# Tokens 4 p + j of a tile on partition p, 2 KB pieces for x, output and returned rows, and the sum of the two choices on VectorE

**Profile.** The page is one execution under the profiler, slowest core; times in us unless marked ns, Lnnn a source line. Parts: engine busy times, 40 slices in busy tenths (PEclk is TensorE's granted clock), DMA queues, the critical chain, the costliest instruction groups (busy, mean ns, idle before and its releaser), DMA issues. The chain is left out here.

```text
span 955.7 us, 16201 instructions
## 1 busy us (share of the span) xinstructions
PE 778.2 (81%) x4687; PEld 580.3 (61%) x4687; DVE 617.3 (65%) x2346; ACT 345.0 (36%) x711; POOL 600.0 (63%) x869
## 2 busy tenths in 40 slices
PE   3889989989899898889888621999999999999500
PEld 1456777657766775667567621677777777777400
DVE  1888998898989989888988623343344333443156
ACT  2433444543453345334532220433333433343100
POOL 5334668887787778778877666155555555555544
PEclk9989999999999899999998655899999999999855
DMA  5894000000000000000000001232222322221098
GB/s 139 333 416 154 1 10 21 18 15 18 20 18 15 17 18 20 12 21 15 24 13 21 24 23 59 79 88 71 83 70 78 82 82 85 79 68 54 27 271 256
DMA packets 75509, 69.69 MB, mean 73 GB/s; under 512 B 8878, under 2 KB 67105, under 8 KB 74418
## 3 DMA queue, kind: packets, MB, share of 16 engines
q1 hardware_dynamic: 57778, 47.69, 15.7%
q0 software_dynamic: 9216, 17.07, 5.5%
q10 hardware_dynamic: 8448, 4.20, 1.5%
HBM read 28.48 MB, written 42.53 MB: 74 GB/s over the span
## 5 line engine op out<-in xcount | busy, mean ns | idle before, releaser
L505 POOL DMA_INDIRECT back<-yo,dest x160 | 156.3, 977 | 59.3 <-issue 59.3
L633 ACT ACTIVATE hid<-bank,b_now 128x512 f32<-128x512 f32 x160 | 109.8, 687 | 178.9 <-PE bank L840 178.4
L848 PEld LDWEIGHTS bank<-w2s,hid 128*128 128x128 f32 x1280 | 149.1, 192 | 18.7 <-issue 18.7
L492 POOL DMA_INDIRECT sent<-pay,slot x128 | 133.7, 1045 | 36.1 <-issue 34.6
L736 PE MATMUL scores<-R,K 128*128 128x128 f32 x896 | 138.4, 303 | 18.1 <-issue 10.8
L736 PEld LDWEIGHTS scores<-R,K 128*128 128x128 f32 x896 | 124.4, 211 | 45.3 <-issue 31.4
L848 PE MATMUL bank<-w2s,hid 128*128 128x128 f32 x1280 | 149.2, 275 | 0.0
L840 PE MATMUL bank<-gotT,w1s 128*128 128x512 f32 x320 | 146.2, 600 | 0.1
L1116 DVE TENSOR_TENSOR yo<-bank,b_rep 128x512 f32<-128x512 f32 x40 | 27.7, 692 | 174.9 <-PE bank L848 169.5
L449 POOL TENSOR_TENSOR K<-K,total 128x256 f32<-128x256 f32 x96 | 73.8, 769 | 59.1 <-PE scores L736 58.9
L995 DVE TENSOR_TENSOR R<-R,total 64x256 f32<-64x256 f32 x192 | 86.9, 453 | 20.6 <-PE scores L736 19.0
(11 more groups left out here) (185 smaller groups left out, 1444.8 us busy)
## 6 DMA issues: line engine op xcount, KB each, us to landing
sent<-hid SPq DMA_DIRECT2D x8, 1320.0 KB, 18.8
got<-sent SPq DMA_DIRECT2D x40, 264.0 KB, 2.8
back<-hid SPq DMA_DIRECT2D x8, 1024.0 KB, 19.8
hid<-back SPq DMA_DIRECT2D x32, 256.0 KB, 4.7
x_all<-in_attn_query_dram SPq DMA_DIRECT2D x16, 256.0 KB, 2.6
out_dram<-x_all ACTq DMA_DIRECT2D x16, 256.0 KB, 4.7
back<-yo,dest POOLq DMA_INDIRECT x160
w1s<-in_ffn_w_dram SPq DMA_DIRECT2D x8, 256.0 KB, 2.8
```

The costliest lines, as they stand in the source:

```text
L492: g.indirect_dma_start(out=sent[:, :], out_offset=bass.IndirectOffsetOnAxis(ap=slot[:, q, k:k + 1], axis=0), in_=pay[:, q, k // TOPK, :], ...
L505: g.indirect_dma_start(out=back[:, :], out_offset=bass.IndirectOffsetOnAxis(ap=dest[:, i % FT, j:j + 1], axis=0), in_=yo[:, q, j, :], in_o ...
L633: a.activation(hid[:, i % 2, f, :], bank[f][:, :], ACT.Gelu_apprx_tanh, bias=b1_now[:, half, f:f + 1]).then_inc(S["gelu_ready"], 1)
L848: last = m.matmul(bank[4 + q][:, j * C:(j + 1) * C], hid[:, q, f, j * P:(j + 1) * P], w2s[:, buf, f, :], start=(f == 0), stop=(f == FB - 1))
```

**Timings so far.**

| | before |
|---|---|
| median time of 3 runs (952.08 to 958.47) | 952.36 us |
| the profiled execution's own time | 957.42 us |
| its span | 955.7 us |
| TensorE / VectorE / GpSimd / ScalarE busy | 778.2 / 617.3 / 600.0 / 345.0 us |
| TensorE busy / VectorE busy, 190 to 286 us | 85.35 / 84.61 us of 96 |
| first load of `back` issued | 907.46 us |
| last VectorE operation begins | 952.11 us |
| moved after 900 us | 12.62 MB |
| load of 256 KB from `back`, median to landing | 4.7 us |
| store of 256 KB, median to landing | 4.7 us |

**Computes.**

```python
# time mix, per sequence, token after token
kv = kt[..., :, None] * vt[..., None, :]
y = einsum('bhi,bhij->bhj', rt, S + u[None, :, :, None] * kv)
S = wt[..., :, None] * S + kv
...
# experts: top 2 of 8 by router logits, places given in the order of the tokens,
# rows beyond an expert's room dropped
x = x + gate_a * time_mix(modulate(norm(x)))
x = x + gate_b * (g1 * expert_e1(h) + g2 * expert_e2(h))
```

**Patch.** A tile's partition p holds tokens 4 p + j in place of 128 j + p, so that one partition's part of x and of the output is 2 KB contiguous in DRAM (before, four pieces of 512 B). `back` is laid out per tile as p, choice, j, so that one DMA reads both choices of a tile, 4 KB contiguous in DRAM per partition. Row numbers of tokens, the second choice's offset and the count of earlier tokens change with it. The recurrence still needs the tokens in order: ScalarE's two passes on turned tiles reorder the columns. In the last stage the sum is VectorE's, two tiles at a time.

```diff
--- before.py
+++ after.py
@@ -102,8 +102,8 @@
     RETURN_BUFS = FB
     assert C == P and T == 2 * TILE and H * HEAD == P and CAP % TILE == 0 and 2 ** LEVELS == P
 
-    x_rows = x.rearrange("b t c -> (b t) c").rearrange("(n j p) c -> n p j c", p=P, j=SUB)
-    out_rows = out.rearrange("b t c -> (b t) c").rearrange("(n j p) c -> n p j c", p=P, j=SUB)
+    x_rows = x.rearrange("b t c -> (b t) c").rearrange("(n p j) c -> n p j c", p=P, j=SUB)
+    out_rows = out.rearrange("b t c -> (b t) c").rearrange("(n p j) c -> n p j c", p=P, j=SUB)
 
     sent = nc.dram_tensor("sent", (E * CAP, ROW), F32).ap()
 
@@ -126,6 +126,7 @@
         upper_f = sb("upper_f", [P, P])
         upper = sb("upper", [P, P], BF16)
         ones = sb("ones", [P, P], BF16)
+        ident_b = sb("ident_b", [P, P], BF16)
         head_of = sb("head_of", [P, H])
         zero_col = sb("zero_col", [P, 1])
         spare = sb("spare", [P, 20])
@@ -362,14 +363,13 @@
 
             for p in range(2):
                 sp.wait_ge(outs[p], 16 * SUB * E * FT // 2)
-            by_choice = back.rearrange("(k n j p) c -> k n p j c", k=TOPK, p=P, j=SUB)
+            by_token = back.rearrange("(n p k j) c -> n p k (j c)", p=P, k=TOPK, j=SUB)
 
             def load_back(group, i):
                 t = group * RETURN_BUFS + i
 
                 until(sp, S["fin_ready"], t - RETURN_BUFS + 1)
-                for k in range(TOPK):
-                    sp.dma_start(returned(k, i), by_choice[k][bass.ds(t, 1)].rearrange("a p j c -> p (a j) c")).then_inc(y_in[i], 16)
+                sp.dma_start(hid[:, :, i, :], by_token[bass.ds(t, 1)].rearrange("a p k r -> p (a k) r")).then_inc(y_in[i], 16)
 
             for i in range(RETURN_BUFS):
                 load_back(0, i)
@@ -404,7 +404,7 @@
 
             def rest_of_constants():
                 g.iota(expert_i[:, :], [[1, E]], base=0, channel_multiplier=0)
-                g.iota(token_i[:, :], [[P, TILES * SUB]], base=0, channel_multiplier=1)
+                g.iota(token_i[:, :], [[TOPK * TILE, TILES], [1, SUB]], base=0, channel_multiplier=TOPK * SUB)
                 g.iota(step_i[:, :], [[0, 1]], base=0, channel_multiplier=1)
                 g.iota(place, [[0, H * SUB], [1, P // 2]], base=0, channel_multiplier=0)
                 g.memset(A[:, :, :, :, :], 0.0)
@@ -508,12 +508,6 @@
 
             expert_steps(pool, E, FT, send_back)
 
-
-            with pool.Fori(0, TILES // RETURN_BUFS) as group:
-                for i in range(RETURN_BUFS):
-                    pool.wait_ge(y_in[i], 16 * TOPK * (group + 1))
-                    g.tensor_tensor(returned(0, i), returned(0, i), returned(1, i), ALU.add).then_inc(S["sum_ready"], 1)
-
         @block.scalar
         def _(act):
             a = nc.scalar
@@ -548,7 +542,7 @@
 
                     until(act, S["v_ready"], n - 1)
                     a.activation(hT[:, q, 0:1], hT[:, 0, TILE:TILE + 1] if q == 1 else zero_col[:, :], ACT.Copy)
-                    a.activation(hT[:, q, 1:TILE + 1], B2, ACT.Identity, bias=mod_cols[:, SA, bass.ds(b, 1)],
+                    a.activation(hT[:, q, 1:TILE + 1].rearrange("c (p j) -> c p j", j=SUB), B2.rearrange("c (j p) -> c p j", j=SUB), ACT.Identity, bias=mod_cols[:, SA, bass.ds(b, 1)],
                                  scale=mod_cols[:, CA, bass.ds(b, 1)]).then_inc(S["hT_ready"], 1)
                 if slot_no == 5:
                     act.wait_ge(S["m1_ready"], n + 1)
@@ -598,7 +592,7 @@
                     normal(SUB * H, lambda j: y[:, j, :], yn, rstd_y).then_inc(S["yn_ready"], 1)
                 if slot_no == 10:
                     act.wait_ge(S["ynT_ready"], t + 1)
-                    a.activation(ynT[:, :], B5, ACT.Identity, bias=vecs[:, LNB:LNB + 1], scale=vecs[:, LNW:LNW + 1]).then_inc(S["ynT_sb"], 1)
+                    a.activation(ynT[:, :].rearrange("c (j p) -> c j p", j=SUB), B5.rearrange("c (p j) -> c j p", j=SUB), ACT.Identity, bias=vecs[:, LNB:LNB + 1], scale=vecs[:, LNW:LNW + 1]).then_inc(S["ynT_sb"], 1)
 
             def rear(slot_no, r, q, b):
                 if slot_no == 6:
@@ -815,10 +809,11 @@
                     if not (isinstance(r, int) and r + 3 >= TILES):
                         pe.wait_ge(S["d1t_ready"], r + 4)
                     at = B7[:, 64:64 + SUB * E]
-                    m.matmul(at, upper[:, :], mask[:, :, :].rearrange("p j e -> p (j e)"), start=True, stop=False)
+                    for j in range(SUB):
+                        m.matmul(at.rearrange("p (j e) -> p j e", e=E), upper[:, :], mask[:, j:j + 1, :].to_broadcast([P, SUB, E]), start=(j == 0), stop=False)
                     for j in range(SUB - 1):
                         later = B7[:, 64 + (j + 1) * E:64 + SUB * E].rearrange("p (j e) -> p j e", e=E)
-                        m.matmul(later, ones[:, :], mask[:, j:j + 1, :].to_broadcast([P, SUB - 1 - j, E]), start=False, stop=False, skip_group_check=True)
+                        m.matmul(later, ident_b[:, :], mask[:, j:j + 1, :].to_broadcast([P, SUB - 1 - j, E]), start=False, stop=False, skip_group_check=True)
                     m.matmul(at.rearrange("p (j e) -> p j e", e=E), ones[:, :], so_far[:, :].unsqueeze(1).to_broadcast([P, SUB, E]),
                              start=False, stop=True).then_inc(S["pos_ready"], 1)
 
@@ -891,6 +886,7 @@
             def make_masks():
                 dve.wait_ge(S["consts"], 2)
                 v.tensor_copy(upper[:, :], upper_f[:, :])
+                v.tensor_copy(ident_b[:, :], ident[:, :])
                 v.tensor_copy(expert_no[:, :], expert_i[:, :])
                 v.tensor_copy(token_no[:, :], token_i[:, :])
 
@@ -1138,7 +1134,7 @@
                 v.tensor_tensor(gate1[:, :], is_first[:, :], got[:, q, :, COL_G1], ALU.mult).then_inc(s, 1)
                 dve.wait_ge(s, step + 2)
                 v.tensor_tensor(gate2[:, :], is_second[:, :], got[:, q, :, COL_G2], ALU.mult).then_inc(s, 1)
-                v.scalar_tensor_tensor(out=dest[:, i % FT, :], in0=is_second[:, :], scalar=float(TOK), in1=got[:, q, :, COL_TOK],
+                v.scalar_tensor_tensor(out=dest[:, i % FT, :], in0=is_second[:, :], scalar=float(SUB), in1=got[:, q, :, COL_TOK],
                                        op0=ALU.mult, op1=ALU.add)
                 dve.wait_ge(s, step + 3)
                 v.tensor_tensor(gate[:, i % FT, :], gate1[:, :], gate2[:, :], ALU.add).then_inc(S["meta_ready"], 1)
@@ -1151,15 +1147,21 @@
 
 
             with dve.Fori(0, TILES // RETURN_BUFS) as group:
-                for i in range(RETURN_BUFS):
+                for i in range(0, RETURN_BUFS, 2):
                     t = RETURN_BUFS * group + i
                     row = group * (RETURN_BUFS // 2) + i // 2
-                    dve.wait_ge(S["sum_ready"], t + 1)
-                    v.tensor_tensor(returned(0, i), returned(0, i), mod_rows[:, bass.ds(row, 1), GB_R, :].to_broadcast([P, SUB, C]),
-                                    ALU.mult).then_inc(S["fin_step"], 1)
-                    dve.wait_ge(S["fin_step"], t + 1)
-                    xr = x_all[:, bass.ds(t * SUB, SUB), :]
-                    v.tensor_tensor(xr, xr, returned(0, i), ALU.add).then_inc(S["fin_ready"], 1)
+                    for k in range(2):
+                        dve.wait_ge(y_in[i + k], 16 * (group + 1))
+                        v.tensor_tensor(returned(0, i + k), returned(0, i + k), returned(1, i + k), ALU.add).then_inc(S["sum_ready"], 1)
+                    for k in range(2):
+                        dve.wait_ge(S["sum_ready"], t + k + 1)
+                        v.tensor_tensor(returned(0, i + k), returned(0, i + k), mod_rows[:, bass.ds(row, 1), GB_R, :].to_broadcast([P, SUB, C]),
+                                        ALU.mult).then_inc(S["fin_step"], 1)
+                    for k in range(2):
+                        dve.wait_ge(S["fin_step"], t + k + 1)
+                        xr = x_all[:, bass.ds((t + k) * SUB, SUB), :]
+                        v.tensor_tensor(xr, xr, returned(0, i + k), ALU.add).then_inc(S["fin_ready"], 1)
+
 
 
 _INS = ["attn_query", "attn_time_maa_x", "attn_time_maa_w", "attn_time_maa_k", "attn_time_maa_v", "attn_time_maa_r",

```

**Predicted.** The prediction took the DMA engines to bound the last stage before the change and VectorE after it. Its sum was 952.4 - 6 (last stage) + 0.5 (recurrent stages) = about 947 us, 8 times in 10 between 940 and 953.

**Effect.** Change in run time: -0.52%.

The changed kernel takes 948.66 us (median of 20 runs, 942.86 to 952.82), the kernel before 952.87 us (20 runs, 950.33 to 958.47). The ratio is 0.9948 with a 95% interval of 0.9931 to 0.9965: faster by about 5 us, 3 to 7 by the interval. The profiled execution of the changed kernel took 952.82 us, its span is 951.1 us.

The account below looks back on a forecast made before the run.

Parts of the forecast that it names:

- 6 forecast: Last stage: moving the sum from GpSimd to VectorE saves 4 to 8 us, taken as 6.
- The DMA engines are the limit, 294 GB/s at a share of 1.01.: Last stage before the change, 914 to 940 us: DMA engines limit; larger pieces moved 416 GB/s at a share of 1.02.
- VectorE becomes the limit, 48 operations at 0.69 us are 33.1 us, and late loads give back 2 to 4 us.: Last stage after: VectorE nearly gapless from 911.4 to 944.5 us, end at 947.4; loads up to 0.7 us late, six times.
- Without GpSimd's additions all VectorE operations take 0.69 us.: Last stage: a VectorE operation takes about 1.5 us beside a GpSimd addition; with the sum moved, all should take 0.69 us.
- At 416 GB/s the traffic needs 30 us.: Last stage: it moves 12.6 MB, 30 us at the 416 GB/s seen while filling in larger pieces.
- The recurrent stages cost 0.5 us more.: Recurrent stages: one more small matmul per tile and 32 columns, at most 3 us, mostly hidden, counted as 0.5 us.
- the forecast's way to a slower kernel: Recurrent stages: stepped ScalarE reads taking twice as long add 25 us, half exposed, time about 960 us; slower by over 1%: 0.10.

**Why the prediction was close, and where its steps missed.**

**The outcome.** 947 us was forecast and 948.66 measured, a gain of 5.4 us forecast and about 5 found (3 to 7 by the interval). The forecast put the whole gain into the last stage, and that stage shrank by 4.6 us (6 forecast) in the profiled executions. The main cause lies in two places. Until the fourth tile was done the stage took 15.3 us before and 12.6 after; the twelve tiles after it took 30.1 and 28.4 us. With only the sum moved to VectorE, which then works on two tiles at a time, the first part took 13.8 us and the second stayed at 30.4; with only the large pieces and the reordered tokens the first stayed at 15.3 us and the second took 28.4. So the large pieces shortened the turns of a loop of load, sum and buffer return, by 1.7 us in all, and the moved sum shortened the first round, by 1.5 us with small pieces and 2.8 us with large ones. The whole stage took 47.2 us with the moved sum alone, 46.4 us with the large pieces alone and 43.6 us with both, against 48.2. Each of these is one profiled execution, and how much a stage varies from one execution to the next is not known.

**"The DMA engines are the limit, 294 GB/s at a share of 1.01."** This step failed. It took a busy share of 1.0 as full. The kernel before itself reached 347 GB/s at a share of 1.16 between 932 and 933 us. With the same 512 B pieces, the sum on VectorE and eight return buffers in place of four, the mean over 23 us was 329 GB/s at a share of 1.17, and the stage fell from 47.2 to 43.1 us. The changed kernel looked as full, with 341 GB/s at 1.00, and moved 392 GB/s with eight buffers; its last stage fell from 43.6 to 37.6 us. The share was high because transfers were under way, not because no more could be. What held the stage was the loop: with four buffers a tile's load can't start before VectorE has finished the tile four before it. In the turns the kernel before was at 314 GB/s, a tenth below the most that the engines moved with small pieces.

**"VectorE becomes the limit, 48 operations at 0.69 us are 33.1 us, and late loads give back 2 to 4 us."** Both terms were mis-sized, in opposite directions. VectorE was busy 29.9 us, since an operation that doesn't depend on its neighbour starts 0.60 us after it, and not 0.69. The waits for loads were 7.0 us. The two errors nearly cancel: 36.9 us came of a forecast of 35 to 37, and that it fits so well is luck. With the loads' wait underrated the reading of the stage was wrong in kind: the forecast has an engine at its limit with small gaps, the trace a loop of 9.5 us for four tiles, of which the landing of a load is 6.1 us. Eight buffers took the waits nearly away.

**"Without GpSimd's additions all VectorE operations take 0.69 us."** This holds. Before, the addition to x took 1.11 us in the mean beside GpSimd; after, 0.68. The third operation was thus nearly free: 32 operations took 29.8 us before, 48 take 31.6 us after, both as sums of durations. The Trainium skill, page "SBUF — State Buffer", section "Who interferes with whom", states that a VectorE instruction with two SBUF inputs contends with a GpSimd instruction that reads SBUF; the trace agrees, with 1.51 us beside and 0.69 us away from a GpSimd addition. But the freed time alone bought 1.0 us of the stage, and nothing in the turns. With large pieces and the sum on GpSimd a load in the loop landed in 4.9 to 5.5 us, with the sum on VectorE in 5.9 to 6.1, and three turns took 28.4 us either way.

**"At 416 GB/s the traffic needs 30 us."** The rate was read from a stretch in which buffers are filled in DRAM, almost only writes. In the last stage's mix of reads and writes, with the second choice and the gate left out so that VectorE has one operation a tile, the kernel moved 403 GB/s, so the floor is an estimated 12.6 / 0.403 = 31 us. The term was right and had no say while four buffers held the loop at 9.5 us.

**"The recurrent stages cost 0.5 us more."** ScalarE's two reordering passes stayed at 0.78 us, so the forecast's way to a slower kernel, stepped reads that take twice as long, did not occur. The forecast counted one more small matmul a tile where there are three (48 more in all, 0.18 us each). What they cost in time is not resolved: the medians differ by 4.2 us and the last stages by 4.6, but the gain is known only to within about 2 us.

**What to carry to other kernels.**

In a loop of load, compute and buffer return, add the turn up (landing, compute until the buffer is free, issue) and compare it with bytes over rate before calling the DMA engines full: a busy share of 1.00 stood here at 340 GB/s, and twice the buffers gave 392. What the engines can move is seen in the trace's own best microseconds, here 347 GB/s in the kernel before and 410 in the changed one, and not in the share. The parts of a turn are not independent: with the sum taken off GpSimd the loads landed later by as much as VectorE was done sooner, and the turn stayed. Larger DRAM pieces shortened it. Where memory lies idle in the last stage, more buffers come first: with large pieces they took 6.0 us more off the stage, beside the 4.6 us of this change, and with small pieces and the sum on VectorE they alone took the stage to 43.1 us, where the change took it to 43.6.

**What the runs showed of the hardware.**

- The DMA engines' busy share is 1.17 at 329 GB/s with 512 B pieces, and the same engines move 392 GB/s at 1.04 with pieces of 2 KB and more (4352 packets for the 8.39 MB loaded, about 1.9 KB each). The share can't be compared between sizes of pieces.
- Mean rates with eight buffers from 911 to 934 us were 329 GB/s with 512 B pieces and 392 GB/s with large ones, a ratio of 0.84; in the best slices of 1.5 us they were 347 and 411, a ratio of 0.84 too. The Trainium skill, page "DMA: Bandwidth & Descriptors", section "Why small descriptors are slow (HBM only)", gives a fixed overhead of about 3 cycles a packet beside one for each 32 B. By that, an estimate is 16 / 19 = 0.84 of full rate for 512 B and 64 / 67 = 0.96 for 2 KB, a ratio of 0.88. The measured ratio is lower, and it decides.
- Reordering 128 x 512 float32 columns while ScalarE reads PSUM in steps cost ScalarE nothing: 0.78 us with and without.
- A load of 512 KB landed in 4.0 us at best and in 5.5 us in the median beside the stores with four buffers; with eight buffers more of them queue and the first buffers' median is 8.0 us, yet the stage is 6.0 us shorter. A longer time to landing is no loss when the loads start early enough.
